# First attention of a two-layer gated block reordered; residual, mask and bias carried by products into PSUM

### What is the reference?

```python
# per core: x (128 x 512), ctx (128 x 512), mask (1 x 512)
# L0 attention: 4 windows of 128 columns, 8 heads of 8; L0 ffn: fp8-quantised product
x = x + tanh(g_xattn[0]) * L0_xattn(layernorm(x), ctx, mask)    # Wo @ gelu(o) + bo, then * mask
x = x + tanh(g_ffn[0])   * L0_ffn(layernorm(x))
x = x + tanh(g_xattn[1]) * L1_xattn(layernorm(x), ctx)          # rmsnorm, 32 query / 8 key heads of 16
x = x + tanh(g_ffn[1])   * L1_ffn(layernorm(x))

# L0_xattn, per window:
q, k, v = Wq @ xp + bq, Wk @ xp + bk, Wv @ cp + bv
attn = softmax(where(mask > 0, q.T k / sqrt(8), -1e9))
out = (Wo @ gelu(attn v) + bo) * mask
# L0_ffn: quantize_fp8(v, s) = clip(v / s, -448, 448).astype(float8_e4m3fn)
out = quantize_fp8(quantize_fp8(x, s_in) @ quantize_fp8(w, s_w).T * s_in * s_w, s_out) * s_out
```

### What does the change do?

The first attention's lists are put in another order: the query product is made in three parts, of 128, 128 and 256 columns, where there were two, of 128 and 384, and the second pair's scores come before the third part; ScalarE's copies of window outputs come one bank later, its weight passes at other places, and the scores of banks 6 and 7 stand behind the value products of bank 1. The residual x is put into the projection's PSUM banks by a product with the identity, the projection adds to it with its weights already multiplied by the gate, and the mask multiplies gelu's result. The bias is a 65th row of the projection's weights, and the mask a 65th row of its input. The statistics are read from these PSUM banks, and the residual is carried on with its mean taken off (yd); GpSimd adds the mean again (x2m) for the later residual. The key products of the second attention move behind the projection, and 5 fillers stand where 8 stood.

```diff
...
         HALF = DM // 2
-        K0P, Q0P, V0P, KV1 = [A, O], [PT[1], PT[0]], A, O
+        K0P, Q0P, V0P, KV1 = [A, O], [PT[1], PT[0], PT[1]], A, O
         O0, O0T, ON0T = [O[:, 0:P], A[:, 0:P]], [O[:, P:2 * P], A[:, P:2 * P]], PT[0]
         WQ1_MEAN, WLOW_MEAN, RSB = SC[3], PT[1], PT[0]
...
             if n % BANKS == BANKS - 1:
                 return SC[(n - 1 - h // (BH // 2)) % S_BANKS][:, at]
             return PT[n % T_BANKS][:, at]
+
+        def query_cols(n):
+            return slice(n * P, (n + 1) * P) if n < 2 else slice(HALF, DM)
         @block.sync
         def _(sp):
...
                 if n < BANKS:
                     w = b // GROUPS
                     pe.wait_ge(S["k0"], w + 1)
-                    pe.wait_ge(S["q0"], min(w, 1) + 1)
+                    pe.wait_ge(S["q0"], min(w, 2) + 1)
                     at = slice(w * P, (w + 1) * P)
                     queries, keys = q0[:, at], k0[:, :, at]
                 else:
...
                     pe.wait_ge(S["probs"], n + 1)
                 else:
                     pe.wait_ge(S["norm"], n - BANKS + 1)
-                if n == 0:
-                    pe.wait_ge(S["q0"], 2)
+                if n < T_BANKS:
+                    pe.wait_ge(S["q0"], n + 2)
                 if n >= T_BANKS:
                     pe.wait_ge(S["probt"], n - T_BANKS + 1)
                 if n == BANKS:
...
                 if c == NCH - 1:
                     last.then_inc(S["kv1_mm"], 1)
+            def residual1_mm(h):
+                mm(Y[h][:, 0:HALF], ident, x[:, h * HALF:(h + 1) * HALF], start=True, stop=False)
+
             def patches(n):
                 return slice(0, P) if n == 0 else slice(P, DM)
...
                 mm(K0P[n][:, at], w0[:, WK0:WK0 + P], xln0[:, at], start=False, stop=True).then_inc(S["k0_mm"], 1)
             def queries0_mm(n):
-                at = patches(n)
+                at = query_cols(n)
                 mm(Q0P[n][:, at], w0[:, WQ0:WQ0 + P], xln0[:, at], start=True, stop=True).then_inc(S["q0_mm"], 1)
             def q1_mm(rep):
...
             keys0_mm(0)
             queries0_mm(0)
             pe.wait_ge(S["xln0"], 2)
+            queries0_mm(1)
             keys0_mm(1)
             score_pair(0)
-            queries0_mm(1)
             score_pair(2)
+            queries0_mm(2)
             for n in range(BANKS):
                 if n == BANKS - 1:
                     last_transposes(n)
...
                         last = mm(V0P[:, w * E0:(w + 1) * E0], ctxn[:, w * P:(w + 1) * P], w0[:, WV0:WV0 + E0],
                                   start=True, stop=True)
                     last.then_inc(S["v0_mm"], 1)
-                if n % 2 == 0 and n + S_LEAD < BANKS:
-                    score_pair(n + S_LEAD)
+                if n == 0:
+                    score_pair(S_LEAD)
                 if n == 4 or n == 6:
                     out0_flip(n // 2 - 2)
                 if n > 0:
                     values(n - 1)
+                if n == 2:
+                    score_pair(n + S_LEAD)
             values(BANKS - 1)
             out0_flip(WIN - 2)
             for w in range(WIN - 2):
                 out0_back(w)
             out0_flip(WIN - 1)
             out0_back(WIN - 2)
+            residual1_mm(0)
+            out0_back(WIN - 1)
+            residual1_mm(1)
+            pe.wait_ge(S["wog"], 1)
+            pe.wait_ge(LD["maskrow"], 16)
+            for h in range(2):
+                pe.wait_ge(S["g0"], h + 1)
+                mm(Y[h][:, 0:HALF], wog[:, :], g0[:, h * HALF:(h + 1) * HALF], start=False, stop=True)\
+                    .then_inc(S["y_mm"], 1)
             pe.wait_ge(LD["wkv1"], 16)
             pe.wait_ge(LD["ctxt"], 16)
-            keys1_mm(0)
-            out0_back(WIN - 1)
-            for c in range(1, NCH):
+            for c in range(NCH):
                 keys1_mm(c)
-            pe.wait_ge(S["gelu"], 1)
-            pe.wait_ge(LD["wo0"], 16)
-            for h in range(2):
-                mm(Y[h][:, 0:HALF], wo0[:, :], g0[:, h * HALF:(h + 1) * HALF], start=True, stop=True)\
-                    .then_inc(S["y_mm"], 1)
             for c in range(NCH):
                 last = mm(KV1[:, P:2 * P], ctxt[:, c, :], wkv1[:, c, P:], start=c == 0, stop=c == NCH - 1)
             last.then_inc(S["kv1_mm"], 1)
...
             last.then_inc(S["wq1_mean"], 1)
-            warm(8, A)
+            warm(5, A)
             pe.wait_ge(S["identb"], 1)
             for c in range(NCH):
                 pe.wait_ge(S["yu"], c // 2 + 1)
...
             def queries0(n):
                 act.wait_ge(S["q0_mm"], n + 1)
-                at = slice(0, P) if n == 0 else slice(P, DM)
+                at = query_cols(n)
                 act.activation(q0[:, at], Q0P[n][:, at], ACT.Identity, bias=bqs[:, 0:1], scale=float(DH0) ** -0.5)\
                     .then_inc(S["q0"], 1)
...
             act.dma_start(cst[:, :], t["cst"]).then_inc(LD["cst"], 16)
             act.dma_start(mask1[:, :], t["mask1"]).then_inc(LD["mask1"], 16)
+            act.dma_start(g0[E0:E0 + 1, :], t["mask1"]).then_inc(LD["maskrow"], 16)
             act.wait_ge(LD["cst"], 16)
             act.activation(gain[:, :], cst[:, GX:GX + 4], ACT.Tanh).then_inc(S["gain"], 1)
...
             queries0(0)
             queries0(1)
             probs(0)
+            queries0(2)
+            weight_size(0)
             probs(1)
+            probs(2)
+
             act.wait_ge(S["zeroed"], 6)
             act.wait_ge(S["v0_mm"], 1)
             vals = V0P[:, 0:WIN * E0].rearrange("p (w g h d) -> p w g h d", w=WIN, g=GROUPS, h=GH)
             for g in range(GROUPS):
                 last = act.activation(v0[:, :, g, :, g * DH0:(g + 1) * DH0], vals[:, :, g, :, :], ACT.Copy)
             last.then_inc(S["v0"], 1)
-            weight_size(0)
-            for n in range(2, BANKS):
-                probs(n)
-                if n in (2, 4, 5):
-                    weight_size(n // 2 if n < 5 else NCH - 1)
-                if n % 2 == 1:
-                    out0_copy(n // 2 - 1)
+            probs(3)
+            weight_size(1)
+            probs(4)
+            out0_copy(0)
+            probs(5)
+            weight_size(2)
+            probs(6)
+            out0_copy(1)
+            weight_size(3)
+            probs(7)
+            out0_copy(2)
             act.activation(spare[:, :], halfm[:, :], ACT.Gelu)
             act.wait_ge(S["on0t_mm"], WIN)
-            act.activation(g0[:, :], ON0T[0:E0, :], ACT.Gelu, bias=cst[0:E0, BV:BV + 1]).then_inc(S["gelu"], 1)
+            for h in range(2):
+                at = slice(h * HALF, (h + 1) * HALF)
+                act.activation(g0[0:E0, at], ON0T[0:E0, at], ACT.Gelu, bias=cst[0:E0, BV:BV + 1]).then_inc(S["gelu"], 1)
             act.wait_ge(LD["wq1"], 16)
...
             def stats(n, src, first=EPS, second=None, op0=ALU.add, op1=ALU.bypass):
                 dve.bn_stats(bn[:, n, :], src).then_inc(S["bn"], 1)
-                dve.wait_ge(S["bn"], n + 1)
+                dve.wait_ge(S["bn"], n + 1 if n == 0 else n)
                 dve.bn_aggr(mv[:, n, :], bn[:, n, :]).then_inc(S["mv"], 1)
                 dve.wait_ge(S["mv"], n + 1)
                 dve.tensor_scalar(ve[:, n:n + 1], mv[:, n, 1:2], first, second, op0, op1).then_inc(S["ve"], 1)
...
             keys0(1)
             row_max(0)
             row_max(1)
+            row_max(2)
             keys0(2)
+            row_max(3)
+            dve.tensor_copy(identb[:, :], ident).then_inc(S["identb"], 1)
+            probt_copy(0)
+            keys0(3)
             dve.tensor_scalar(lim[:, L_IN:L_IN + 1], cst[:, S_IN:S_IN + 1], -1.0, cst[:, S_IN:S_IN + 1], ALU.mult, ALU.max)\
                 .then_inc(S["lim"], 1)
             dve.wait_ge(S["lim"], 1)
...
                               ALU.mult, ALU.mult).then_inc(S["lim"], 1)
             dve.tensor_tensor(fac[:, F_PROD:F_PROD + 1], lim[:, L_IN:L_IN + 1], cst[:, S_W:S_W + 1], ALU.mult)\
                 .then_inc(S["fac"], 1)
-            row_max(2)
-            keys0(3)
-            row_max(3)
-            probt_copy(0)
             for n in range(S_LEAD, BANKS, 2):
                 row_max(n)
                 probt_copy(n - 3)
...
             probt_copy(BANKS - 2)
             out0_scale(1)
             last_probt_copy(BANKS - 1)
+            dve.wait_ge(S["gain"], 1)
+            dve.wait_ge(LD["wo0"], 16)
+            dve.tensor_scalar(wog[:, :], wo0[:, :], gain[0:E0 + 1, 0:1], None, ALU.mult).then_inc(S["wog"], 1)
             out0_copy(WIN - 1)
             out0_scale(WIN - 2)
             out0_scale(WIN - 1)
-            dve.wait_ge(LD["w0"], 16)
-            dve.tensor_copy(identb[:, :], ident).then_inc(S["identb"], 1)
             dve.wait_ge(S["fac"], 1)
             dve.wait_ge(S["gain"], 1)
             dve.tensor_tensor(fac[:, F_OUT:F_OUT + 1], fac[:, F_PROD:F_PROD + 1], inv[:, 2:3], ALU.mult)\
...
             dve.wait_ge(S["fac"], 2)
```

(75 more changed lines are left out.)

### What does the profiler show before the change?

How to read it: one execution, slowest core, us unless ns; L and a number is a source line. 1 busy time by engine, 2 the same in 40 slices (tenths; PEclk the granted TensorE clock), 3 DMA queues, 4 the chain that set the end, 5 groups by cost and what they waited for, 6 DMA issues and landing times.

```text
span 73.4 us, 1318 instructions; the slowest of 8 cores (72.8 to 73.4 us)
## 1 busy us (share of the span) xinstructions
PE 62.4 (85%) x437; PEld 36.6 (50%) x437; DVE 48.1 (66%) x122; ACT 39.0 (53%) x142; POOL 26.7 (36%) x41
## 2 busy tenths in 40 slices
PE   5999959967775889999899799999799998998450
PEld 2334528634443457643375288776465553446120
DVE  0075898992863867996949963756899884074440
ACT  0610168792899837965249320399999910112300
POOL 6330030199998996007000020007949630002000
PEclk9999999999999999999999999999999999999985
DMA  0899999989995000000000000000000000000004
GB/s 4 256 86 143 200 390 379 392 200 123 249 373 205 33 0 4 0 0 0 0 9 0 0 0 0 0 0 0 0 9 0 0 0 0 0 0 0 0 0 143
DMA packets 2247, 5.87 MB, mean 80 GB/s; under 512 B 385, under 2 KB 833, under 8 KB 1986
## 3 DMA queue, kind: packets, MB, share of 16 engines
q1 hardware_dynamic: 1952, 5.65, 28.4%
q10 hardware_dynamic: 290, 0.15, 0.7%
HBM read 5.54 MB, written 0.26 MB: 79 GB/s over the span
## 4 chain that ended last, share of the span: by engine, by line
PE 28%; POOL 22%; DVE 19%; DMA 11%; issue 11%; ACT 3%; SPq 1%; DVEq 1%; ACTq 0%; POOLq 0%
DMA wf<-in_wf 11%; PE SC L335 5%; POOL wt L894 5%; POOL wu L896 5%; PE SC L212 4%; POOL ws L886 4%; PE O L319 3%; POOL wq L903 3%; POOL wm L891 2%; PE PT L231 2%; DVE bn L601 2%; POOL rs L864 2%; DVE nmax L666 2%; DVE probt L677 2%; PE PT L465 2%
## 5 line engine op out<-in xcount | busy, mean ns | idle before, releaser
L666 DVE TENSOR_REDUCE nmax<-SC 128x4 f32<-128x512 f32 x16 | 10.8, 683 | 3.8 <-PE SC L212 3.6
L487 ACT ACTIVATE prob<-SC,nmax 128x128 f32<-128x128 f32 x32 | 11.4, 461 | 2.8 <-DVE nmax L666 2.8
L231 PE MATMUL PT<-w,prob 128*128 128x128 f32 x56 | 9.1, 285 | 2.6 <-ACT prob L485 2.0
L677 DVE COPY probt<-PT 128x512 f32<-128x512 f32 x14 | 9.6, 682 | 2.4 <-PE PT L231 2.3
L864 POOL TENSOR_TENSOR rs<-ve,halfm 128x1 f32<-128x1 f32 x4 | 2.5, 622 | 22.4 <-DVE ve L605 22.4
L869 POOL TENSOR_TENSOR prob<-prob,prec 128x512 f32<-128x512 f32 x7 | 7.2, 1039 | 7.9 <-DVE prec L671 7.9
L487 ACT ACTIVATION_READ_ACCUMULATOR prob<-SC,nmax 128x1 f32 x32 | 9.3, 301 | 0.0
L231 PEld LDWEIGHTS PT<-w,prob 128*128 128x128 f32 x56 | 5.9, 140 | 6.6 <-ACT prob L485 3.4
L485 ACT ACTIVATE prob<-SC,nmax 128x128 f32<-128x128 f32 x32 | 9.0, 410 | 0.0
L188 PE MATMUL SC<-warm_src 128*128 128x512 bf16 x19 | 7.2, 537 | 0.9 <-POOL warm_src L906 0.9
L212 PE MATMUL SC<-k,q 64*128 64x256 f32 x32 | 4.5, 401 | 1.8 <-ACT prob L485 1.0
(11 more groups left out here) (170 smaller groups left out, 116.4 us busy)
## 6 DMA issues: line engine op xcount, KB each, us to landing
wf<-in_wf SPq DMA_DIRECT2D x2, 512.0 KB, 8.8
wq<-in_wq SPq DMA_DIRECT2D x1, 1024.0 KB, 11.0
wo<-in_wo SPq DMA_DIRECT2D x1, 1024.0 KB, 15.9
wkv<-in_wkv SPq DMA_DIRECT2D x1, 512.0 KB, 10.7
wlow<-in_wlow SPq DMA_DIRECT2D x1, 272.0 KB, 15.8
x<-in_x SPq DMA_DIRECT2D x1, 256.0 KB, 3.0
ctxn<-in_ctxn SPq DMA_DIRECT2D x1, 256.0 KB, 8.6
ctxt<-in_ctxt SPq DMA_DIRECT2D x1, 256.0 KB, 10.9
```

Of the source, the lines that this page charges most:

```text
L231: last = pe.transpose(probt_bank(n, h), prob[:, n % P_BUFS, h, :], ident)
L487: last = act.activation(out, src, ACT.Exp, bias=nmax[:, n, h:h + 1], accum_out=psum_[:, n - BANKS, h:h + 1])
L666: dve.tensor_reduce(nmax[:, n, :], SC[n % S_BANKS][:, :].rearrange("p (h j) -> p h j", h=BH), AX_X, ALU.max, negate=True).then_inc(S["nmax ...
L677: dve.tensor_copy(probt[:, n % 2, :], PT[n % T_BANKS][:, :]).then_inc(S["probt"], 1)
```

### How long did it take before?

| What | Value |
|---|---|
| Time, median of 3 runs | 75.32 us (75.27 to 75.43) |
| Profiled execution: its own time | 75.17 us |
| Profiled execution: span of the slowest core, 7 | 73.4 us |
| Spans of all cores | 72.8 to 73.4 us |
| Busy: TensorE, VectorE, ScalarE, GpSimd | 62.4, 48.1, 39.0, 26.7 us |
| Chain that ended last, by engine | TensorE 28%, GpSimd 22%, VectorE 19%, DMA 11% |

### What did the forecast say?

The prediction took the first attention, then TensorE's gapless queue behind the projection, as the bound: 1.5 us of the gains left, 75.3 - 1.5 gives 73.8, with new waits 73.9 us, range 73.1 to 74.8.

### What happened to the run time?

Run time went down by 1.4%.

The changed kernel takes 74.31 us (median of 4 runs, 74.21 to 74.35) against 75.36 us before (75.27 to 75.43): ratio 0.986, 95% interval 0.984 to 0.988, 1.05 us less. The ratios leave out executions that were slow because cores of one die had a lower granted clock; medians and ranges hold all of them. The profiled execution took 74.35 us; its slowest core, 3, spans 72.2 us.

A forecast was written before the change was run, and what follows sets the result against it.

The forecast's parts named there:

- The attention ends 1.9 us sooner: First attention, up to 28 us: its new order saves 2.2 us, counted as 1.9 because VectorE and TensorE are nearly full.
- a first exponential that begins sooner: First attention: the narrower second query product lets the first exponential on ScalarE begin some 0.6 us sooner.
- a circle: First attention: ScalarE's copy, a value product and scores waited on each other; ScalarE stood idle 1.61 us, which reordering removes.
- TensorE's list ends last behind the projection: Output projection and normalisation: statistics' root would come some 2.5 us sooner, but TensorE's queue, without a gap, then ends last.
- The second transposes 1.5 us sooner: Transposes of the quantised rows: start at 35.0 instead of 36.49, leaving 1.5 us of the attention's and statistics' gain.
- the mask pass and the identity product: Ahead of the last back-transpose: they add about 0.3 us before the projection's end, which then comes at 28.2.
- from the projection's end to the second transposes 6.8 us were counted: TensorE's queue from 28.2: keys 0.9, value products 0.9, mean 3.44, five fillers 1.2, to 34.7; transposes at 35.0.
- with a little lost to new waits: Whole kernel: a small loss to new waits lifts the forecast from 73.8 to 73.9 us.
- keys 0.9: TensorE's queue behind the projection: the second attention's key products, moved there, add 0.9 us.
- mask and residual 0.3: TensorE's queue ahead of the projection's end: mask pass and identity product add about 0.3 us.
- 0.7 for three fillers: TensorE's queue ahead of the second transposes: three fillers gone take off 0.7 us.

### Why was the prediction right, and what it did not see?

**The outcome.** 73.9 us was predicted, in a range of 73.1 to 74.8, and 74.31 measured. The main cause is that the attention's new order, the moved weight passes of GpSimd with it, gives 2.1 us and that the new way to carry residual, mask, bias and statistics, with the key products moved and 5 fillers for 8, takes half of it back. With the new order alone the kernel took 73.25 us; with the new rest alone 76.59 us; before 75.36 us.

**The attention ends 1.9 us sooner.** Right in size, by luck in its parts: gelu starts 17.00 us after the first row maximum instead of 18.93. The prediction counted 2.2 us, cut to 1.9: 0.6 for a first exponential that begins sooner, and 1.6 for a circle, in which ScalarE's copy waited for a value product that stood behind scores which waited for ScalarE. Undoing the circle alone in the kernel before brought gelu to 17.09, so it was the wait that mattered there, with nearly all of the gain. The first exponential did begin 0.60 us sooner, and in the changed kernel the narrower query product is worth 1.29 us at gelu: with two parts again it started at 18.29. Putting the circle back in the changed kernel changed nothing (17.00), since there the scores were already free to run and VectorE's list held the stage: ScalarE waited 1.19 us for its copy and had room for it. Moving a product of VectorE that took 1.09 us beside GpSimd to where it took 0.15 brought gelu to 16.00, though the kernel then took 75.39 us: the projection ended only 0.16 us sooner, and TensorE's clock fell on some cores. The gains of the parts don't add.

**TensorE's list ends last behind the projection, so the sooner statistics count for little.** Right, but not the whole reason. The root ended 3.64 us sooner than before, the transposes started 1.74 us sooner. Removing the five fillers took the kernel from 74.31 to 73.41 us, and moving the four key products into TensorE's wait ahead of the projection to 73.59 us; neither moves the root. But the sooner root doesn't even reach the transposes' input. With the attention's order alone the root ends 1.05 us later than in the changed kernel, and the last rounded row is ready 0.38 us sooner (24.53 against 24.91 us after the first row maximum). In the changed kernel ScalarE's rounding pass starts 1.5 us behind the root, since it stands behind copies that wait for the second attention's value products, and these now stand behind the moved key products; with the key products ahead of the projection the row was ready at 24.01. The prediction had no term for that. With the attention's order alone that row was ready 0.48 us before the transposes, so its 8 fillers cost time too; no run takes them out there.

**The second transposes 1.5 us sooner.** The sum gave 1.5; 1.74 was measured from the first row maximum, and 1.56 was left at the clip behind the fp8 product; the first transposes, which are also needed, came only 1.27 us sooner. Within it one term was too small: the mask pass and the identity product were to cost 0.3 us ahead of the projection's end. From gelu to that end it took 2.49 us instead of 1.86, so 0.63 more: by the timeline gelu's first half is masked only after a weight pass of 0.68 us, which stands ahead of the mask in VectorE's list; no run moves that pass alone. The opposite error made up for it, which was luck: from the projection's end to the second transposes 6.8 us were counted and 6.26 passed, as the mean began 0.70 us later behind it than before, where 0.9 was counted, and the transposes came right behind the fillers, where 0.3 more was counted.

**What failed: "with a little lost to new waits", 0.1 us.** It was 0.5 us (0.18 + 0.34), outside the stretch that was counted. The narrow query product in front of the first scores makes every core's first row maximum 0.18 us later (2.15 us behind the first key pass; 1.97 before and again when that product was put back behind the scores). And all kernels with the new residual path took 2.12 to 2.21 us more than the span of their slowest core, all without it 1.78 to 1.82. Those 0.34 us were found in no row; one candidate, not tried, is the added load of the mask row.

**What it did not say.** That the new rest, taken by itself, costs time. It had most of the terms: keys 0.9 and mask and residual 0.3 on TensorE's list against 0.7 for three fillers, 0.5 us net (0.73 measured at the first transposes), and a gain in the statistics that this list and ScalarE's hide. Nor did it say that the attention's gain needed the move of GpSimd's last weight scale. In the kernel before, the chain that ended last ran through the load of the fp8 weights (11% of the span) and GpSimd (22%, most of it passes over them) to the last weight pass, which VectorE runs ahead of the residual, and so to the root. The timeline of its core 7 has that wait:

```profile
28.75 0.69 DVE L683 SCALAR_TENSOR_TENSOR wt<-wa,ws 128x512 f32<-128x512 f32 x1 [0.48 <-POOL ws L886]
...
30.09 0.87 DVE L752 SCALAR_TENSOR_TENSOR y<-SC,cst,maskb 128x256 f32<-128x256 f32 x2
```

With the circle undone and GpSimd's order kept, VectorE waited 2.52 us for that scale, and the root stayed at 24.74 us after the first row maximum. The kernel took 76.05 us, more than before, because on five of eight cores TensorE's clock fell behind a wait of 1.56 us; the cores that kept it ended as before. No run moves that scale alone.

### What carries over to other kernels?

When one engine's list runs without a gap up to the point where the stages meet, cost every change by what it adds to that list, and to the lists that wait for it, and try the parts of a change alone: here a part that ends the root of its statistics 1.05 us sooner makes the kernel 1.06 us slower. Move work that is ready early (the key products) into that engine's waits, not behind them. Before shortening a stage, find what else arrives at its end at the same time.

### What did the runs show of the hardware?

**A 128x1 pass of VectorE can cost 1.1 us.** The product of two 128x1 tiles in SBUF took 0.15 us with GpSimd idle and 1.09 us beside a GpSimd subtraction, ending with it (15.42 and 15.41); a pass of the same size with one tensor input, begun beside the same subtraction, took 0.21 us. A larger pass with one tensor input, 65x128, took 0.27 us when it began ahead of GpSimd's subtraction and 1.12 beside one. This agrees with the Trainium skill, page "SBUF — State Buffer", section "SBUF: two separate sides", by which a VectorE instruction in a two-port mode, or with two SBUF inputs against a GpSimd instruction that reads SBUF, and GpSimd's lock each other out for a whole instruction. Which mode a pass ran in no trace here shows. Moving the 128x1 product and the two passes that feed it to where GpSimd was idle brought gelu 1.0 us sooner (16.00 against 17.00).

**A short wait of TensorE can cost more than itself.** With the small passes moved, TensorE waited 1.81 us ahead of the projection on every core. On three of eight the granted clock fell to 0.50 behind it for some 3 us, and the slowest of them spanned 73.4 us where unaffected ones spanned 71.4 to 72.2. In each of 10 runs one to five cores spanned 72.8 to 73.4 us, with a mean clock of 0.967 to 0.977. In the changed kernel TensorE waited 0.98 us there; in its profiled run no clock fell before 69 us, and in its 4 runs no core's mean was under 0.984. Without the five fillers, where the transposes waited 0.16 us, no clock fell before 69 us either. The length of the wait doesn't decide it alone: with the query product in two parts the clock of one core fell to 0.50 from 18 to 21 us, behind a wait of 0.86 us, and in nine of 10 runs one or two cores had a mean of 0.964 to 0.971; and with the old order of scores and copy in the changed kernel, where the wait was again 0.98 us, one core of eight had 0.964 in one of 4 runs. What decides which cores fall stays open. The Trainium skill, page "TensorE: Matmul & The Clock Gate", Part 1, names two states, 1.2 and 2.4 GHz; the granted clocks of 0.50 and 1.00 here are these two.
